# Separate signals for the stored diagonal and off-diagonal blocks, an earlier lane load, and a later start of two block inversions in the first stage of a decoder kernel

## What was changed

The semaphore `ud_stored` counts only the diagonal blocks' stores now (64 for a head), and a new one, `uo_stored`, the off-diagonal ones (32 for a head); the waits are split accordingly. SyncE's program changes its order: the lane loads of groups 0 and 1 no longer wait for the off-diagonal stores of the last head, and `lanes(1)`, with head 7's diagonal stores ahead of it, now stands before `inverse_in(0)`. On VectorE, in slots 24 and 42 the convolution's taps now come first, and the preparation of the lanes with the first 4 (slot 24) or 3 (slot 42) steps of the inversion follows behind them; before, the preparation came ahead of the taps and those steps were interleaved with them.

```diff
+                def blocks_off(head):
+                    g, h = divmod(head, HG)
+                    sp.wait_ge(gram_used, 2 * head + 2)
                     for b in range(2):
                         sp.dma_start(UO[g, b, :, h].rearrange("t s x -> s t x"),
-                                     K[b * T:b * T + BLK, :, h, BLK:]).then_inc(ud_stored, 16)
+                                     K[b * T:b * T + BLK, :, h, BLK:]).then_inc(uo_stored, 16)
 
                 def lanes(g):
-                    sp.wait_ge(ud_stored, 96 * HG * (g + 1))
+                    sp.wait_ge(ud_stored, 64 * HG * (g + 1))
...
                         sp.wait_ge(sol_ready, 8 * (g - 1) + 4)
+                    sp.wait_ge(uo_stored, 32 * HG * (g + 1))
                     for b in range(2):
...
                 for head in range(4):
                     blocks(head)
+                    if head < 3:
+                        blocks_off(head)
                 lanes(0)
+                blocks_off(3)
                 for head in range(4, 7):
                     blocks(head)
+                    blocks_off(head)
                 inverse_out(0)
-                inverse_in(0)
                 blocks(7)
                 lanes(1)
+                inverse_in(0)
+                blocks_off(7)
                 off_diagonal(0)
                 blocks(8)
+                blocks_off(8)
                 off_diagonal(1)
-                blocks(9)
-                blocks(10)
-                blocks(11)
+                for head in range(9, 12):
+                    blocks(head)
+                    blocks_off(head)
                 inverse_out(1)
                 lanes(2)
                 inverse_in(1)
...
                     for g in range(2):
-                        if s == seen(g):
-                            inv = eliminate(g)
-                            advance(inv, 1)
-                        if 0 <= s - seen(g) < 13 + 3 * g:
+                        if 0 < s - seen(g) < 13 + 3 * g:
                             k, span = s - seen(g), 13 + 3 * g
                             work.append(islice(inv, 62 * (k + 1) // span - 62 * k // span))
                     weave(*work)
+                    for g in range(2):
+                        if s == seen(g):
+                            inv = eliminate(g)
+                            advance(inv, 1 + 62 // (13 + 3 * g))
```

More of the change, by code:

```diff
@@ L546, in stage1 @@
         gram_ready, gram_used = sem("gram_ready"), sem("gram_used")
-        ud_stored, ue_loaded, yd_stored = sem("ud_stored"), sem("ue_loaded"), sem("yd_stored")
+        ud_stored, uo_stored = sem("ud_stored"), sem("uo_stored")
+        ue_loaded, yd_stored = sem("ue_loaded"), sem("yd_stored")
         xf_loaded, uo_loaded, y_done, yn_set = sem("xf_loaded"), sem("uo_loaded"), sem("y_done"), sem("yn_set")
@@ L1105, in room @@
                     if n >= 2:
-                        act.wait_ge(ud_stored, 96 * H)
+                        act.wait_ge(ud_stored, 64 * H)
+                        act.wait_ge(uo_stored, 32 * H)
                     if n >= 4:
@@ L1410, in gram_use @@
                         if g:
-                            v.wait_ge(ud_stored, 96 * HG * g)
+                            v.wait_ge(ud_stored, 64 * HG * g)
+                            v.wait_ge(uo_stored, 32 * HG * g)
                     t = slice(4 * j, 4 * j + 4)
```

## The computation

```python
q, k, v = (short_conv(x @ W, conv_w) for ...)       # 4 taps, then SiLU
q, k = l2norm(q), l2norm(k)                         # heads of 128; v has heads of 32
beta = sigmoid(x @ Wb); g = -exp(A_log) * softplus(x @ Wa + dt_bias)
def step(S, (qt, kt, vt, gt, bt)):                  # scan over the 64 tokens, per head
    S = S * exp(gt)
    delta = (vt - kt @ S) * bt
    S = S + kt[:, None] * delta[None, :]
    return S, qt @ S
x = layernorm(x + (o * rsqrt(mean(o * o) + eps) * norm_w * silu(x @ Wg)) @ Wo)
x = layernorm(x + cross_attention(x, ctx))
x = layernorm(x + moe(x))
```

## Baseline

| | us |
|---|---|
| median of 3 runs | 827.15 (824.09 to 828.38) |
| profiled execution, its own time | 823.14 |
| its span in the trace | 821.4 |
| PE busy | 715.3 (87%) |
| DVE busy | 664.8 (81%) |
| ACT busy | 515.0 (63%) |
| POOL busy | 391.8 (48%) |

### Profiler output for the unedited kernel

One profiled execution on the slowest core, in us unless ns is written; L12 is line 12 of the kernel. 1 busy time (PEld: TensorE's weight loads), 2 busy tenths in 40 slices (PEclk: granted clock), 3 DMA queues, 4 the chain that ended last, 5 costly groups with the idle time before them and its releaser, 6 DMA issues.

```text
span 821.4 us, 19233 instructions
## 1 busy us (share of the span) xinstructions
PE 715.3 (87%) x6981; PEld 480.8 (59%) x6981; DVE 664.8 (81%) x1276; ACT 515.0 (63%) x1531; POOL 391.8 (48%) x432
## 2 busy tenths in 40 slices
PE   3699977888889975787799999999999779999996
PEld 1255555566675842454466666666666547777775
DVE  4979899699897986899999999989999984544443
ACT  4489866757157894786677878777878522423231
POOL 1854445346534578766645555555556651000000
PEclk9989999999777999899999999999999999999999
DMA  6021101410583411322300000000003000000000
GB/s 217 3 72 19 43 11 20 101 24 14 124 266 79 130 28 51 104 88 88 142 1 2 1 0 0 0 0 0 1 2 111 1 1 1 14 9 6 6 7 14
DMA packets 59271, 36.98 MB, mean 45 GB/s; under 512 B 41184, under 2 KB 50240, under 8 KB 59200
## 3 DMA queue, kind: packets, MB, share of 16 engines
q1 hardware_dynamic: 59200, 36.03, 15.6%
HBM read 30.99 MB, written 5.03 MB: 44 GB/s over the span
## 4 chain that ended last, share of the span: by engine, by line
PE 34%; DVE 14%; ACT 7%; issue 4%; POOL 2%; DVEq 0%; ACTq 0%; POOLq 0%
PE scb L1957 3%; PE pv L1977 3%; PE vb L1932 3%; PE ptb L1984 3%; PE pjC L1932 3%; ACT qT L2160 3%; PE ptb L2084 3%; PE scb L2084 3%; PE pjB L1932 2%; ACT kT L2160 2%; PE pjA L2059 2%; PE pjC L2059 2%; PE vb L2059 2%; PE pjB L2059 2%; PE ptb L1967 2%
## 5 line engine op out<-in xcount | busy, mean ns | idle before, releaser
L2290 POOL TENSOR_TENSOR rq<-rq,mhalf 128x4 f32<-128x4 f32 x96 | 110.8, 1154 | 7.5
L1232 POOL TENSOR_TENSOR acc<-acc,far 128x488 f32<-128x488 f32 x54 | 57.9, 1073 | 84.3 <-DVE acc L1397 84.3
L1397 DVE SCALAR_TENSOR_TENSOR acc<-ring,cw,acc 128x504 f32<-128x504 f32 x108 | 79.1, 734 | 9.8 <-ACT far L1024 8.6
L2308 POOL TENSOR_TENSOR sc<-sc,rc 128x512 f32<-128x512 f32 x32 | 33.3, 1042 | 77.4 <-DVE rc L2401 77.4
L727 PE MATMUL ring<-region 128*128 128x512 f16 (+1 forms) x156 | 51.1, 342 | 20.8 <-DVE acc L1397 14.9
L1023 ACT ACTIVATE acc<-ring,cw 128x512 f32<-128x512 f32 x54 | 36.9, 683 | 39.1 <-PE ring L729 38.0
L2338 POOL TENSOR_TENSOR gs_xq<-gs_xq,spare 128x1 f32<-128x1 f32 x8 | 1.5, 190 | 123.3 <-DVE gs_xq L2550 123.3
L728 PE MATMUL ring<-region 128*128 128x512 f16 (+1 forms) x156 | 51.1, 341 | 0.0
L729 PE MATMUL ring<-region 128*128 128x512 f16 (+1 forms) x156 | 50.9, 341 | 0.0
L2160 ACT ACTIVATE qT<-pjA,prm 128x512 f32<-128x512 f32 x32 | 24.9, 777 | 39.0 <-PE pjA L1946 39.0
L1957 PEld LDWEIGHTS scb<-kT,qT 128*64 128x64 f32 x1024 | 33.2, 140 | 24.7 <-ACT kT L2160 21.2
(11 more groups left out here) (365 smaller groups left out, 2289.3 us busy)
## 6 DMA issues: line engine op xcount, KB each, us to landing
region<-in_w SPq DMA_DIRECT2D x8, 512.0 KB, 4.7
region<-in_wproj SPq DMA_DIRECT2D x8, 512.0 KB, 4.0
region<-in_wu SPq DMA_DIRECT2D x4, 704.0 KB, 6.3
gs_xq<-in_w SPq DMA_DIRECT2D x4, 640.0 KB, 5.5
kq<-in_w SPq DMA_DIRECT2D x4, 512.0 KB, 7.1
region<-in_wd SPq DMA_DIRECT2D x4, 512.0 KB, 5.6
ud_dram<-region SPq DMA_DIRECT2D x48, 32.0 KB, 1.7
Ue<-ud_dram SPq DMA_DIRECT2D x3, 512.0 KB, 3.6
```

The lines of the kernel that those rows point to most:

```text
L1232: pool.tensor_tensor(a[:, :, 3:], a[:, :, 3:], f[:, :, 0:T - 3], ALU.add).then_inc(summed, 1)
L1397: i = v.scalar_tensor_tensor(dst, src, cw[:, c, 3 - tap:4 - tap], dst, ALU.mult, ALU.add)
L2290: pool.tensor_tensor(rq[:, c], rq[:, c], mhalf[:], ALU.pow).then_inc(rq_done.sem, 1)
```

## On the chip

Run time went up by 1.2%.

| | before | after |
|---|---|---|
| median, us | 826.37 (4 runs) | 835.0 (4 runs, 832.79 to 841.5) |
| span of the profiled execution | 821.4 | 833.3 |

The ratio after to before is 1.012, with a 95% interval of 1.0091 to 1.0149: some 8 to 12 us slower, where about +3 us was forecast. The time, 835.0, lies just above the forecast range. One of the ten executions with the return put back (first experiment) was slow, at 3852 us, and its ratio leaves that one out.

A forecast was written before the change was run, and what follows sets the result against it. VectorE was taken to set the pace; some 3.4 us lost in slot 42, less perhaps half a microsecond given back behind it, with slot 24 about even, made about +3 us: 830.0 us, range 824.5 to 834.5.

The forecast's parts named there:

- the late return: Before TensorE's first solve: return loads issued at 155.7 to 158.2 land at about 161, so TensorE waits from 155.
- what stands behind the stall: TensorE's first solve (2.05 us) and slot 42's projection (1.4) end near 164.4, ScalarE's taps near 165.8.
- the stretch behind: Behind slot 42: gives back perhaps half a microsecond of the some 3.4 us lost.
- the forecast loss: On VectorE, slot 42 ends near 170.5 us instead of 167.1, some 3.4 us lost.
- The expected gain: In slot 42 on VectorE: the earlier lane load removes the 3.67 us wait for group 1's lanes.
- The rival named in the prediction: Inverse lands before TensorE's queue runs dry: removed wait counts less 0.8 us, about 824 us; faster by over 0.5%: 0.13.
- In slot 24: On VectorE: only 0.7 us of waiting at stake, replaced by a similar wait for taps.

The follow-up runs named there:

- first experiment: The kernel after the change with the four loads returning inverse 0 put back ahead of head 7's stores and the lane load: 826.7 us beside 825.78, ratio 1.0014.

## Review

### Why the direction was right and the size was not

The prediction said that loading the lanes (the blocks that VectorE inverts) of group 1 ahead of the returning inverse of group 0 would remove VectorE's wait for the lanes, but make TensorE's first solve wait for the inverse, for about +3 us in sum. The kernel took 835.0 us instead of 826.37, a ratio of 1.012 (1.0091 to 1.0149). The direction came as forecast, but the prediction held a change within 0.5% for more likely (0.52) than a loss above 0.5% (0.35).

**The main cause, as predicted: the late return.** SyncE issues its transfers in one order. With the lane load ahead, the return was issued at 154.38 us instead of 150.51, and TensorE, which runs its program in order, waited 5.86 us in front of the first solve, until 160.13; the prediction said from 155 to 161. With nothing but the return put back ahead of the lanes, the kernel took 826.7 us beside 825.78, a ratio of 1.0014 (0.9987 to 1.0042). With nothing but the return moved in the kernel before, it took 835.56 (1.0064 to 1.0155). So the order of these four loads is the loss; the split signals and the later start of the inversions cost nothing measurable.

**The term that was mis-sized: what stands behind the stall.** Behind the wait stand the first solve and the projection of slot 42 (the loop step in which the second inversion starts). The prediction priced them at the durations they had before, 2.05 and 1.4 us. They took 3.63 us and, from 163.69 to 166.42, 2.7 us, because TensorE's granted clock, 1.00 from 149.80 to 164.40 us before, averaged 0.76 there after the change: behind 5.86 us of standing still it ran at 1.2 GHz (0.50 from 160 to 166 us). VectorE waited 10.28 us for slot 42's taps (its share of the convolution, which comes after TensorE's projection and ScalarE's taps), where the prediction's times give 7.3 (158.5 to 165.8). With the wait filled by 24 products that nobody reads, the clock stayed at 1.00, the solve took 2.06 us and VectorE waited 7.44 us, as the prediction had it, with 832.65 us for the kernel. The Trainium skill states the rule in "TensorE: Matmul & The Clock Gate", Part 1, "What's actually happening": full rate is not the default, activity releases the throttle. This trace agrees, with 3.63 against 2.05 us for the same solve behind a stall. Where the solve was moved behind the next projection, the trace differs: TensorE was busy without a gap from 161.20 to 180.40 us, and the clock stayed at 0.50 all that time.

**The second step that failed: the stretch behind.** The prediction let the stretch behind slot 42 give back half a microsecond. Instead VectorE waited another 6.4 us there for taps (16.7 us in all from 164 to 262 us, less the 10.28), where there was none before. Before the change TensorE stood ahead of VectorE when the inversion began: slot 43's projection was done by 162.0 us, and VectorE added its taps from 167.05. After the stall it had no such lead: ScalarE's tap for slot 44 waited 4.80 us for TensorE's projection, and VectorE 2.72 us in turn for the tap; before, ScalarE waited 3.61 us at that place and VectorE not at all. In the run with the filled wait 3.5 us of these waits were left. The first of them, 1.00 us for slot 44's taps, came while the clock was still 1.00 (from 149.8 to 175 us), so the lost lead costs time by itself; the largest, 1.80 us, came after the clock had fallen again. How much of the 6.4 us is the lost lead and how much the clock was not measured apart.

**How the loss splits.** Counted from the storing of inverse 0, VectorE began slot 43's taps 6.5 us later than before, where the prediction has 3.4 us lost; with the wait filled it was 3.6 us. It ended the second inversion 13.0 us later, and 7.3 us with the wait filled. So the clock behind the stall added some 3 us to the forecast loss, and the stretch behind another 6.5 us. In time, the filled wait took 832.65 us beside 825.78 (1.0043 to 1.0103); the return put back gave 1.0014 (0.9987 to 1.0042). These intervals only just do not overlap: most of the loss, some 0.6%, stays when TensorE does not slow down in the wait, and belongs to the stall with what follows from it in the stretch behind. The rest is what the clock in the wait adds, 2.4 us by the medians (832.65 to 835.0) and some 4 us by the ratios (1.0073 to 1.012), with intervals that overlap. Where the first solve was moved behind the next projection, filling the wait was worth 8.1 us by the medians (839.68 to 831.59) and 5 us by the ratios, again with intervals that overlap.

**The expected gain never arrived.** The 3.67 us for which VectorE had waited for its lanes did vanish after the change, under the longer wait for the taps. Even with the return in its old place, 3.00 us of waiting remained, 1.60 for taps and 1.40 for lanes, since the lane load took 5.9 us to land instead of 4.4. The Trainium skill says in "DMA: Bandwidth & Descriptors", "Issuing engines are not separate DMA queues", that transfers run on the same 16 engines and interleave. With the transfers around it in three different orders the same load landed in 3.4, 4.4 and 5.9 us, which fits that; no run here loads the lanes alone, and which transfer makes the difference is not shown.

**The rival named in the prediction**, that the inverse lands before TensorE runs out of work (about 824 us), did not happen: TensorE's last product ahead of the solve began at 153.89 us, and the inverse landed 6 us later. In slot 24 the prediction saw only 0.7 us at stake and about no change; the first inverse was stored 1.0 us earlier after the change (146.84 us instead of 147.88). That is no sure gain: the other four runs with the later start of the inversion stored it at 146.59 to 147.48 us, and the kernel before with only the return moved at 147.54.

### What to carry to other kernels

A transfer that moves ahead in one queue pushes back those behind it, so look up which engine waits for each of these and what stands behind that wait in its program; here 3.67 us of VectorE's idle time were removed for 5.86 us of TensorE's. Price the work behind a TensorE stall like this one (5.86 us) at the durations of the lower clock (3.63 us for a solve of 2.05), and do not count on the stretch behind to absorb a stall when the stalled engine is the one that runs ahead and feeds the bound one. Where the wait cannot be removed, filling it with products that nobody reads may give a part back; here VectorE's wait behind it fell from 10.28 to 7.44 us, and the time by 2 to 4 us, within overlapping intervals.

### What the runs showed of the hardware that was not expected

Moving the first solve behind slot 42's projection did not help, and seemed worse (839.68 us, 1.0055 to 1.0198). Behind a wait of only 4.98 us TensorE was busy without a gap from 161.20 to 180.40 us, and yet the granted clock stayed at 0.50: it still took 0.63 us for a product of slot 43's projection at 170 us, and again from 178 us on. So two slots were fed late, and VectorE waited 8.73 and 6.75 us. With 4.70 us of products in that same wait, its two waits were 3.75 and 2.33 us. What kind of work brings the clock back was not tested.
